# One block for retention attention and MLP, two sets of MLP sums, and a 64-column rest in the shared expert

### What does this kernel compute?

```python
h = _layernorm(x) * (1 + ca) + sa
x = x + ga * _L0_attn_ref(h, ...)        # retention, then the MLP below
    residual = x2                         # x2 = h + silu(g) * rms(o) @ out_w
    h = rms(x2, final_norm_w)
    h = gelu(h @ fc1_w + fc1_b)           # 256 -> 1024
    return residual + h @ fc2_w + fc2_b   # 1024 -> 256
h = _layernorm(x) * (1 + cb) + sb
x = x + gb * _L0_ffn_ref(h, ...)
    shared = (silu(x @ gate) * (x @ up)) @ down   # 704 gate and 704 up columns
    sparse = sum over the 4 chosen of 16 experts
```

### What was edited?

Attention and MLP now emit into one block, without a barrier between them. The steady loop over tiles is as before; the last four turns are written out, with the first group's MLP steps placed between the attention steps on each engine. The MLP's hidden sums go to two banks instead of four, its output sums alternate between two sets of two banks, and its last groups are no longer a hardware loop. The GELU bias, the residual's rows and the filling of the dispatch buffer are requested after attention's last loads; the shared expert's weights are loaded when the last attention tile is done, and split in the MLP's second group. In the shared expert there are five blocks of 128 columns and one that holds the last 64 gate and the last 64 up columns side by side; its second product puts the high and low parts of 64 hidden columns on 128 partitions, so that two matmuls stand where three stood.

```diff
+        # ScalarE, behind attention's loop
+        of(evacuate_oT, NT - 1)
+        mlp.ahead.gelu(0)
+        of(split_yT, NT - 2)
+        of(square_o, NT - 1)
+        mlp.ahead.gelu(1)
+        of(split_x2T, NT - 3)
+        of(square_x2, NT - 2)
+        mlp.ahead.gelu(2)
+        of(scale_x2, NT - 2)
+
+        mlp.ahead.gelu(3)
+        of(split_yT, NT - 1)
...
+        # TensorE, behind attention's loop
+        of(project_out, NT - 3)
+        mlp.ahead.first_product(0)
+        of(retain, NT - 1)
+        of(attend, NT - 1)
+
+        mlp.ahead.first_product(1)
+        of(transpose_y, NT - 2)
+        mlp.ahead.first_product(2)
+        mlp.ahead.second_product(0)
+        of(transpose_o, NT - 1)
+        of(transpose_x2, NT - 3)
+        mlp.ahead.first_product(3)
+        mlp.ahead.second_product(1)
+        of(project_out, NT - 2)
+
+        mlp.ahead.first_product(4)
+        mlp.ahead.second_product(2)
+        of(transpose_y, NT - 1)
+        of(transpose_x2, NT - 2)
+        mlp.ahead.first_product(5)
+        mlp.ahead.second_product(3)
+        of(project_out, NT - 1)
+
+        mlp.ahead.first_product(6)
+        mlp.ahead.second_product(4)
+        mlp.ahead.first_product(7)
+        mlp.ahead.second_product(5)
+        of(transpose_x2, NT - 1)
...
-        hidden = [bank[n] for n in (0, 1, 2, 7)]
-        outs = bank[3:5]
-        b_tr, b_lg = bank[5], bank[6]
+    hidden = [bank[n] for n in (7, 5)]
+    outs = [[bank[3], bank[0]], [bank[1], bank[4]]]
+    b_tr, b_lg = bank[2], bank[6]
...
+        sp.wait_ge(S["fill"], 1)
+        for n in range(ETILES // 4):
+            sp.dma_start(unused[n, :, :, :], fill[:, :, :]).then_inc(s_filled, 16)
+
+        sp.wait_ge(before["x2_lo"], NT)
+        load_shared(0)
+        load_shared(1)
...
+        for g in range(1, NG):
+            for b in range(FB):
+                gelu(g, b)
+                if g == 1 and b < SCH:
+                    st, dst = chunk(b)
+                    act.wait_ge(S[f"st_in{b % 2}"], (b // 2 + 1) * 16)
+                    nc.scalar.copy(dst[0], st).then_inc(S["w_hi"], 1)
...
+        # first_product
+        wait(pe, S["act"], n - 1)
...
             def first_product(g, b):
                 n = g * NB + b
-                start, m = SBLOCKS[b]
                 cols = bass.ds(g * G, G)
-                for part, dst, done, free in ((0, gate_b, "g_ps", "act"), (SI, up_b, "u_ps", "hid")):
-                    wait(pe, S[free], n - 1)
+                for part, dst, done in ((0, gate_b, "g_ps"), (SFULL * P, up_b, "u_ps")):
+                    if b == LAST and done == "u_ps":
+                        continue
+                    start = part + b * P if b < LAST else 2 * SFULL * P
...
-                    for j, (an, wn) in enumerate(((0, 0), (0, 1), (1, 0))):
+                    for an, wn, m in ((0, 0, P), (0, 1, P), (1, 0, P)) if b < LAST else ((0, 0, P), (0, 1, HROWS)):
```

More of the change, by code:

```diff
@@ L8 @@
 from contextlib import ExitStack
+from dataclasses import dataclass
 import numpy as np
@@ L90, in upto, with mlp_buffers @@
     return min(t + 1, NT) if isinstance(t, int) else t + 1
+RING1 = 4
+@dataclass
+class Stage:
+    sync: object
+    gpsimd: object
+    scalar: object
+    vector: object
+    tensor: object
+    done: dict
+    ahead: object = None
+def mlp_buffers(sb):
+    b1, b2 = sb("b1", [P, FB]), sb("b2", [P, E])
+    wr = sb("wr", [P, KB, NR])
+    xt, res = sb("xt2", [P, TPG, E]), sb("res", [P, TPG, E])
+    stats = sb("m_st6", [P, 2, 6]), sb("m_mv", [P, 2, 2]), sb("m_ve", [P, 2, 1]), sb("m_rstd", [P, 2, 1])
+    xn, hT32 = sb("m_xn", [P, 2, E]), sb("hT32", [P, 2, KB, P])
+    fill, spare = sb("fill", [P, 4, ROW]), sb("spare", [P, 4], mybir.dt.int32)
+    return b1, b2, wr, xt, res, stats, xn, hT32, fill, spare
 def build(nc, io, out):
@@ L143, in build, with at @@
                 wf2 = [sb(f"wf2_{n}", [P, FB, E], F32R) for n in ("hi", "lo")]
-                setup_and_attention(nc, io, scopes, sb, sem, wait, alone, bank, ident, neghalf, eps, modb, gb,
-                                    h_all, x2T, wf1, wf2)
-                release_sems()
+                place = [nc.sbuf_base + 31 & ~31]
+                act1 = sb("act1", [P, 2, G])
+                a1 = [sb(f"a1_{n}", [P, RING1, G], F32R) for n in ("hi", "lo")]
+                near = mlp_buffers(sb)
+                def at(name, shape, dt=F32):
+                    offset = place[0]
+                    place[0] = offset + 4 * int(np.prod(shape[1:])) + 31 & ~31
+                    return nc.alloc_sbuf_tensor_at(name, shape, dt, offset=offset)
+                wmod, w2_32 = at("wmod", [P, KB, 6 * E]), at("w2_32", [P, FB, E])
+                place[0] = nc.sbuf_base + 31 & ~31
+                early = sb("early", [P, (TPG + 2) * E])
                 scopes.append(late)
@@ L159, in build, with _ @@
                 scopes.pop()
-                mlp(nc, io, scopes, sb, sem, wait, alone, bank, ident, neghalf, eps, modb, h_all, x2T, wf1, wf2, h3T,
-                    rows, logits, order, chosen, before_tile, ebefore, wsg, dram, s_filled)
+                retention = attention(nc, io, at, sem, wait, alone, bank, ident, neghalf, eps, modb, gb, h_all, x2T, wf1, wf2, wmod, w2_32)
+                forward = mlp(nc, io, sem, wait, alone, bank, ident, neghalf, modb, h_all, x2T, wf1, wf2, act1, a1, near, early, h3T,
+                              rows, logits, order, chosen, before_tile, ebefore, wsg, dram, s_filled, retention.done)
+                with nc.Block() as block:
+                    @block.sync
+                    def _(sp):
+                        retention.sync(sp, forward)
+                        forward.sync(sp)
+                    @block.gpsimd
+                    def _(pool):
+                        retention.gpsimd(pool, forward)
+                        forward.gpsimd(pool)
+                    @block.scalar
+                    def _(act):
+                        retention.scalar(act, forward)
+                        forward.scalar(act)
+                    @block.vector
+                    def _(dve):
+                        retention.vector(dve, forward)
+                        forward.vector(dve)
+                    @block.tensor
+                    def _(pe):
+                        retention.tensor(pe, forward)
+                        forward.tensor(pe)
                 release_sems()
@@ new lines, with mlp, chunk, sync @@
+@dataclass
+class Ahead:
+    load_spare: object = None
+    empty_rows: object = None
+    gate_bias: object = None
+    add_bias: object = None
+    gate_x2: object = None
+    residual: object = None
+    gelu: object = None
+    split: object = None
+    first_product: object = None
+    second_product: object = None
+def mlp(nc, io, sem, wait, alone, bank, ident, neghalf, modb, h_all, x2T, wf1, wf2, act1, a1, near, early, h3T,
+        rows, logits, order, chosen, before_tile, ebefore, wsg, dram, s_filled, before):
+    b1, b2, wr, xt, res, (st6, mv, ve, rstd), xn, hT32, fill, spare = near
+    RING = RING1
+    h3 = early[:, 0:TPG * E].rearrange("p (t e) -> p t e", e=E)
+    versus = early[:, TPG * E:(TPG + 2) * E].rearrange("p (t e x) -> p t e x", t=2, x=NX)
+    STAGE = 10
+    stage = rows[:, STAGE:NT, :].rearrange("p t c -> p (t c)")[:, 0:2 * KB * GU].rearrange("p (c k n) -> p c k n", c=2, k=KB)
+    names = """st_in0 st_in1 w_hi w_lo zeros spare_in fill gab xb b1in b2in wr_in x_in0 x_in1 x_in2 x_in3 res1 res f_ps act a_hi a_lo fc2 x3
+        st6 mv ve rstd xn hm h3 tr_ps h32 hi lo lg_ps lg versus ahead order chosen start before
+        x3_out row_out0 row_out1 row_out2 row_out3 tab_in""".split()
+    S = {n: sem("m_" + n) for n in names}
+    x_tiles = io["L0_attn_x"].rearrange("a (t p) e -> (a t) p e", p=P)
+    hidden = [bank[n] for n in (7, 5)]
+    outs = [[bank[3], bank[0]], [bank[1], bank[4]]]
+    b_tr, b_lg = bank[2], bank[6]
+    SKEW = 2
+    TAIL = FB - TPG
+    SCH = 2 * SI // GU
+    ahead = Ahead()
+    def chunk(n):
+        cols = slice(n * GU, n * GU + GU)
+        return stage[:, n % 2, :, :], [w[:, :, cols] for w in wsg]
+    def sync(sp):
+        def load_x(g, i):
+            wait(sp, S["res"], (g - 1) * TPG + i + 1)
+            sp.dma_start(xt[:, i, :], x_tiles[g * TPG + i, :, :]).then_inc(S[f"x_in{i}"], 16)
+        def store(t, i):
+            sp.wait_ge(S["x3"], per(1, t))
+            sp.dma_start(x3_tiles[t, :, :], h_all[:, t, :]).then_inc(S["x3_out"], 16)
+            sp.wait_ge(S["h3"], per(1, t))
+            sp.dma_start(rows[:, t, 0:E], h3[:, i, :]).then_inc(S[f"row_out{i}"], 16)
+        def load_shared(n):
+            wait(sp, S["w_lo"], n - 1)
+            sp.dma_start(stage[:, n % 2, :, :], io["shared_gu"].rearrange("(k p) n -> p k n", p=P)[:, :, n * GU:n * GU + GU]).then_inc(S[f"st_in{n % 2}"], 16)
+        x3_tiles = dram["x3_rows"].rearrange("(t p) e -> t p e", p=P)
+        unused = dram["dispatched"].rearrange("(m r p) c -> m p r c", r=4, p=P)
```

(294 more changed lines are left out.)

1419 lines of the change are left out of this document (583 added, 836 removed).

### What did one profiled run look like?

How to read it: one execution, slowest core, us unless ns; L and a number is a source line. 1 busy time by engine, 2 the same in 40 slices (tenths; PEclk the granted TensorE clock), 3 DMA queues, 4 the chain that set the end, 5 groups by cost and what they waited for, 6 DMA issues and landing times. The chain is left out here.

```text
span 713.1 us, 14835 instructions
## 1 busy us (share of the span) xinstructions
PE 557.8 (78%) x4194; PEld 483.9 (68%) x4195; DVE 475.8 (67%) x1174; ACT 285.0 (40%) x692; POOL 346.9 (49%) x424
## 2 busy tenths in 40 slices
PE   4368898999874999788568989991699999999800
PEld 1256777777752888677446867880599999999800
DVE  0568888788750647575856687563677777777758
ACT  2244544554531645343213523431444444444300
POOL 1126576667753437465733777731044444444510
PEclk9589999999995999999859999995599999999955
DMA  9221211221002664352123655665744444443187
GB/s 306 77 75 38 76 48 65 74 70 41 29 1 69 214 182 147 107 183 71 39 79 92 215 186 176 207 197 167 200 150 142 129 125 128 128 131 111 66 309 302
DMA packets 66123, 91.82 MB, mean 129 GB/s; under 512 B 8545, under 2 KB 56481, under 8 KB 66081
## 3 DMA queue, kind: packets, MB, share of 16 engines
q1 hardware_dynamic: 56144, 69.79, 32.2%
q0 software_dynamic: 6912, 19.01, 7.4%
q10 hardware_dynamic: 3024, 2.50, 1.1%
HBM read 53.23 MB, written 35.95 MB: 125 GB/s over the span
## 5 line engine op out<-in xcount | busy, mean ns | idle before, releaser
L1635 POOL DMA_INDIRECT results<-yb,xe x80 | 76.7, 959 | 112.1 <-DVE yb L1718 111.2
L1289 POOL DMA_INDIRECT dispatched<-rows,slot x64 | 66.7, 1042 | 30.2 <-issue 14.9
L1767 PE MATMUL bank<-wgu_hi,xT_hi 128*128 x160 | 60.8, 380 | 2.4 <-DVE xT_lo L1699 2.4
L1712 DVE TENSOR_TENSOR e_hT_lo<-bank,e_hT_hi 128x256 fp32r<-128x256 f32 x80 | 34.0, 425 | 32.8 <-ACT e_hT_hi L1668 31.9
L978 DVE TENSOR_TENSOR a_lo<-act,a_hi 128x512 fp32r<-128x512 f32 x32 | 28.3, 884 | 39.2 <-ACT a_hi L944 38.8
L1767 PE MATMUL bank<-wgu_lo,xT_hi 128*128 x160 | 53.2, 333 | 0.0
L1767 PE MATMUL bank<-wgu_hi,xT_lo 128*128 x160 | 53.0, 332 | 0.0
L541 DVE TENSOR_TENSOR probs<-bank,causal 128x512 f32<-128x512 f32 x64 | 42.2, 684 | 9.5 <-PE bank L673 9.5
L1751 PE MATMUL bank<-ident,xe 128*128 128x128 f32 x160 | 32.2, 286 | 20.3 <-DMA xe<-dispatched 19.6
L434 POOL TENSOR_TENSOR orms<-omse,neghalf 128x16 f32<-128x16 f32 x16 | 46.7, 2920 | 1.6 <-POOL omse L431 0.8
L1668 ACT CAST e_hT_hi<-bank 128x256 fp32r<-128x256 f32 x80 | 29.9, 373 | 39.8 <-PE bank L1775 39.7
(11 more groups left out here) (234 smaller groups left out, 1901.9 us busy)
## 6 DMA issues: line engine op xcount, KB each, us to landing
dispatched<-fill SPq DMA_DIRECT2D x20, 520.0 KB, 6.6
xe<-dispatched SPq DMA_DIRECT2D x80, 130.0 KB, 2.3
trig<-t_trig SPq DMA_DIRECT2D x16, 512.0 KB, 3.6
stage<-expert_gu SPq DMA_DIRECT2D x16, 352.0 KB, 3.9
wgu_hi<-results SPq DMA_DIRECT2D x11, 512.0 KB, 7.2
xt<-L_attn_x SPq DMA_DIRECT2D x32, 128.0 KB, 2.9
wgu_lo<-results SPq DMA_DIRECT2D x5, 512.0 KB, 16.9
x_rows<-h_all SPq DMA_DIRECT2D x16, 128.0 KB, 2.0
```

Of the source, the lines that this page charges most:

```text
L1289: pool.indirect_dma_start(out=dram["dispatched"], out_offset=bass.IndirectOffsetOnAxis(ap=slot[:, k, t:t + 1], axis=0), in_=rows[:, t, :], ...
L1635: pool.indirect_dma_start(out=dram["results"], out_offset=bass.IndirectOffsetOnAxis(ap=xe[:, r, E:E + 1].bitcast(INT), axis=0), in_=yb[:, ...
L1712: nc.vector.tensor_tensor(hT[1][:, q, :], hT_bank[p][:, 0:2 * P], hT[0][:, q, :].bitcast(F32), ALU.subtract).then_inc(S["h_lo"], 1)
L1767: mm = nc.tensor.matmul(gu_bank[p][:, 0:GU], xT[xn_][:, p, k, :], wgu[wn][:, k, e, :], start=(k == 0 and i == 0), stop=(k == KB - 1 and i ...
```

### How fast was the old version?

| what | value |
|---|---|
| median of three runs | 714.75 us |
| profiled execution, its own time | 714.85 us |
| its span in the trace | 713.1 us |
| mean granted clock of TensorE | 0.899 of full speed |
| TensorE busy | 557.8 us (78%) |
| VectorE, ScalarE, GpSimd busy | 475.8, 285.0, 346.9 us |

### What was expected?

The prediction took the chain of the last attention tiles' small steps to set the pace at the hand-over, and TensorE in the shared expert. Sum: 714.75 - 17 - 4 + 4 - 5.5, about 692 us, range 680 to 704 us.

### Did it help?

Faster: a run takes 2.8% less time than it did.

The changed kernel takes 695.83 us (691.1 to 698.94), the kernel before 715.56 us in the same ten rounds: a ratio of 0.9723 with a 95% interval of 0.9692 to 0.9754. The profiled execution took 699.11 us, its span is 697.3 us. It is the longest of the twelve on record, so the two profiled spans differ by 15.8 us where the medians differ by 19.7 us.

A forecast was written before the change was run, and what follows sets the result against it.

The forecast's parts named there:

- The hand-over from attention to the MLP: Attention's end: the first MLP group's 20 us run in the last turns' gaps, last transpose near 236 us; gain about 17 us.
- The second set of sums: MLP output sums: two sets of banks take away the wait for the read-out, 6.9 us in all; 4 us gain counted.
- Splitting the shared weights in the second group: MLP's second group: splitting, with loads starting only at attention's end and two hidden banks, stalls about 4 us.
- The shared expert: Shared expert: 6 first-product and 4 second-product matmuls fewer per group, 7.4 us with TensorE full; 5.5 us gain counted.
- The slower side: Hand-over: some eight ScalarE table reloads and in-order queues eat all 22 us, ending near 719 us; chance of slower 0.04.

### Why was the prediction right in sum and wrong in two terms?

The main cause of the 19.7 us lies between attention and the shared expert: the MLP's first group now runs in the gaps of attention's last turns (that order alone is worth 9.1 us), and a second set of banks for the MLP's output sums takes away TensorE's wait for their read-out (10.8 us). The shared expert's edit, from which 5.5 us were forecast, costs time.

- **The hand-over from attention to the MLP, forecast 17 us: right, a little less.** The forecast followed the new order through the queues and put attention's last transpose near 236 us with the first group's work done by then; it came at 235.25 us, and the second group began at 235.39 us instead of 250.43 us, 15.0 us earlier. With the first group put behind attention's last step, and everything else of the change kept, the kernel took 705.0 us: 9.1 us of the gain are the order alone. The granted clock of TensorE from 210 to 230 us was 0.52 before and 1.00 after. Attention itself reached the last tile's products with V 2.4 us later than before the change; why stays open.
- **The second set of sums, forecast 4 us: right in direction, much too small.** The forecast came from the 6.9 us that TensorE waited for the read-out. With one set of banks in the changed kernel that wait is 13.0 us and the kernel takes 706.6 us, 10.8 us more than with two. A wait measured in the old order was taken as the price in the new one. VectorE does the same routing work ahead of the read-out of the second and third groups in both orders, but with one set it comes to that read-out 11.3 us behind the next group's first product, where it took 9.2 us before. GpSimd adds the residual's rows earlier now and is busy for 11.0 of those 11.3 us, against about 4 of 9.2 us before; the low part of one hidden block takes VectorE mostly 1.2 us beside such additions and 0.7 us while GpSimd is idle. This is read from the traces and no run changed it by itself.
- **Splitting the shared weights in the second group, forecast 4 us of cost: not shown.** With one set the three later groups take 30.7, 33.9 and 36.9 us where they took 28.0, 33.3 and 35.8 us before the change, 4.4 us more in all, but the wait for the read-out alone grew by 6.1 us. With two sets the second group, which has the splitting, takes 28.3 us. No run moved the splitting back. This cost and the gain from the second set were forecast to cancel; together they gave 7.1 us, the difference between the 15.0 us at the second group's start and the 22.1 us at the MLP's end.
- **The shared expert, forecast 5.5 us of gain: wrong, a cost of 2 to 4 us.** The step that failed counts TensorE as full in the whole stretch, so that 10 matmuls fewer in each of the four groups of rows are 1.9 us less in each. The row that shows TensorE full, 440 to 460 us, lies in the last two groups. Three things stand against the step.
  - The eight matmuls in the last block's second product alternate between 128 and 64 rows, and their weight loads no longer run ahead: they start 0.31 us apart instead of 0.12 us, so 8 of them take 2.4 us where 12 took 1.4 us. With 128 rows in each the kernel took 690.8 us, 5.0 us less, and the block 119.0 instead of 123.5 us. With the shared expert's edit undone the block took 119.8 us and the kernel 693.3 us. The Trainium skill, "TensorEngine Tiling (Array Packing)", section "Key Properties", says that a change of tiling mode drains the engine, and its section "Available Configurations" has 64 rows as a mode of their own. The trace fits this with 0.31 against 0.12 us; what it shows is the late weight load.
  - In the first two groups TensorE is not what sets the pace. From VectorE's first multiplication of gate by up columns to that of the third group it takes 59.2 us before the change, 59.5 us after, and 59.5 us also with 128 rows and with the bank moved as well: VectorE does the routing work between its steps, 5.0 us a block in three blocks of the second group. So half of the matmuls that went could not shorten the block.
  - The last gate and up columns share a bank that only VectorE's product sets free. In the third group TensorE waits 2.14 us for it, the granted clock is 0.66 over the next 5 us, and twelve matmuls take 4.2 us. With these columns in another bank, on top of the 128 rows, a wait of 1.90 us came instead at the end of the second group, ahead of the last block's own product, and behind it again a granted clock of 0.66 over 5 us. From VectorE's first step of the third group to the block's last matmul it then took 41.6 us, against 45.6 us before the change, about what the forecast has for these two groups (3.7 us). But the block was only 2.5 us shorter than before the change, 117.3 us, and the kernel took 691.2 us, no less than with the 128 rows alone: by the trace a 2 MB load, which may start only when the dispatch has ended, runs beside the last stores. That dispatch does not shrink was said in the forecast; that it leaves so little of the gain was not.
- **The slower side** (a table load at each change of function, about eight) did not come: ScalarE loads its GELU table once, at 210.34 us, and the squares and copies between the GELUs need none.

The sum came out near the forecast, 695.8 us against 692 us, partly by luck: the second set of sums gave 7 us more than counted, and the shared expert about 8 us less.

### What carries over to other kernels?

A chain of small steps at the end of a stage is best filled with the next stage's independent work, and following the in-order queues step by step gave its end within a microsecond here. Before fewer matmuls are counted as less time, see whether TensorE sets the pace in each group of the stretch, not only over a part of it. A smaller matmul can cost more than a full one: here matmuls of 64 rows between matmuls of 128 rows cost more than twice as much as full ones, and padding them to 128 rows gained 5.0 us.

### What did the runs show of the hardware?

Matmuls of 256 columns that alternate between 128 and 64 rows start 0.31 us apart, each with its weight load in front of it; between equal row counts they start 0.12 us apart. The 96-row matmuls of the kernel before, which follow 128-row ones once per block, showed no such cost: 0.12 us as well. TensorE, busy 6.2 of 10 us from 402 to 412 us with waits of up to 2.1 us, was granted 0.66 of its clock in the next 5 us, with 0.50 (1.2 GHz) in the middle of them (with 128 rows, matmuls of 512 columns were 0.63 us long in the same place instead of 0.39 us). In the two other kernels with the same shared expert, those without the new order and with one set of sums, it was granted 0.69 over 5 us from 415.9 and 417 us on, behind a wait of 1.9 us. With the shared expert's edit undone, and before the change, its longest waits in the second to fourth groups were 0.6 and 1.4 us, and it kept the full clock there.

VectorE's low part of a hidden block in the MLP (128 rows by 512) took 0.69 us while GpSimd was idle, and in most cases 1.1 to 1.3 us while GpSimd added the residual's rows.
